# One program in place of two, with half of the tokens ahead between the two attentions

**Profile.** The page is one execution under the profiler, slowest core; times in us unless marked ns, Lnnn a source line. Parts: engine busy times, 40 slices in busy tenths (PEclk is TensorE's granted clock), DMA queues, the critical chain, the costliest instruction groups (busy, mean ns, idle before and its releaser), DMA issues. The chain is left out here.

```text
span 202.8 us, 6045 instructions; the slowest of 8 cores (196.7 to 202.8 us)
## 1 busy us (share of the span) xinstructions
PE 171.6 (85%) x2399; PEld 121.8 (60%) x2399; DVE 154.3 (76%) x288; ACT 137.1 (68%) x218; POOL 99.4 (49%) x106
## 2 busy tenths in 40 slices
PE   1997679798599996999989998975979799998674
PEld 1831247475476673677777676953856556665463
DVE  3479988999679999789998988575179666968431
ACT  2125279799679998799998978516708347554572
POOL 0228998596896976979959330017032010202310
PEclk9999789999889999699999999999699759999999
DMA  3799523323323142342331300000000000000001
GB/s 112 218 265 331 131 64 81 80 68 95 82 70 88 49 110 62 75 106 51 94 93 29 81 5 0 3 0 13 3 0 0 0 3 2 3 3 0 2 3 52
DMA packets 11723, 12.81 MB, mean 63 GB/s; under 512 B 3056, under 2 KB 8848, under 8 KB 11568
## 3 DMA queue, kind: packets, MB, share of 16 engines
q1 hardware_dynamic: 11552, 12.17, 23.1%
q10 hardware_dynamic: 144, 0.26, 0.4%
HBM read 4.82 MB, written 0.26 MB: 25 GB/s over the span
## 5 line engine op out<-in xcount | busy, mean ns | idle before, releaser
L957 DVE TENSOR_TENSOR ah_pt_lo<-m_banks,ah_pt_hi 128x1024 f16<-128x1024 f32 x32 | 39.0, 1220 | 5.7 <-ACT ah_pt_hi L756 5.6
L949 DVE TENSOR_REDUCE ah_neg_max<-m_banks 128x2 bf16<-128x1024 f32 x32 | 38.9, 1214 | 1.4 <-PE m_banks L607 1.2
L748 ACT ACTIVATE m_banks<-m_banks 128x1024 f32<-128x1024 f32 x32 | 32.6, 1020 | 5.6 <-PE m_banks L568 5.5
L756 ACT ACTIVATE ah_pt_hi<-m_banks 128x1024 f16<-128x1024 f32 x32 | 32.8, 1025 | 0.9
L634 PE MATMUL m_banks<-ah_v_hi,ah_pt_hi 128*128 128x65 f16 x256 | 27.6, 198 | 0.3 <-DVE ah_heads_out L966 0.3
L635 PE MATMUL m_banks<-ah_v_lo,ah_pt_hi 128*128 128x64 f16 x256 | 27.4, 195 | 0.0
L636 PE MATMUL m_banks<-ah_v_hi,ah_pt_lo 128*128 128x65 f16 x256 | 27.3, 196 | 0.0
L634 PEld LDWEIGHTS m_banks<-ah_v_hi,ah_pt_hi 128*128 128x128 f16 x256 | 23.6, 99 | 5.7 <-issue 5.5
L593 PE MATMUL m_banks<-ah_cross 128*128 128x128 f16 x256 | 20.3, 224 | 5.9 <-DMA ah_cross<-ah_rot_lo 5.9
L636 PEld LDWEIGHTS m_banks<-ah_v_hi,ah_pt_lo 128*128 128x128 f16 x256 | 24.0, 99 | 0.0
L635 PEld LDWEIGHTS m_banks<-ah_v_lo,ah_pt_hi 128*128 128x128 f16 x256 | 24.0, 100 | 0.1
(11 more groups left out here) (219 smaller groups left out, 416.7 us busy)
## 6 DMA issues: line engine op xcount, KB each, us to landing
ah_sin_part<-ah_qk_full SPq DMA_DIRECT2D x48, 64.0 KB, 2.1
ah_cross<-ah_rot_hi SPq DMA_DIRECT2D x32, 64.0 KB, 2.0
ah_cross<-ah_rot_lo SPq DMA_DIRECT2D x32, 64.0 KB, 2.0
p_w_raw<-in_w_a SPq DMA_DIRECT2D x1, 1152.0 KB, 9.4
aw_cos<-in_cos SPq DMA_DIRECT2D x2, 256.0 KB, 5.3
aw_sin<-in_sin SPq DMA_DIRECT2D x2, 256.0 KB, 6.5
aw_wo<-in_wo_a SPq DMA_DIRECT2D x1, 512.0 KB, 8.9
p_w_raw<-in_w_a SPq DMA_DIRECT2D x2, 192.0 KB, 5.0
```

What stands on the lines that cost most here:

```text
L748: act.activation(turned[:, u % 2, :, :, :], turned[:, u % 2, :, :, :], ACT.Exp).then_inc(exp_ready, 1)
L756: act.activation(pt_hi[:, u, :, :, :], turned[:, u % 2, :, :, :], ACT.Copy).then_inc(pt_hi_ready, 1)
L949: dve.tensor_reduce(neg_max[:, u, :], scores[:], AX.X, ALU.max, negate=True).then_inc(max_ready, 1)
L957: dve.tensor_tensor(pt_lo[:, u, :, :, :], turned[:, u % 2, :, :, :], pt_hi[:, u, :, :, :], ALU.subtract).then_inc(pt_split, 1)
```

**Old kernel.**

| | before |
|---|---|
| median of 3 runs | 203.82 us |
| the profiled execution's own time | 204.64 us |
| its span on the slowest core | 202.8 us |
| spans of the 8 cores | 196.7 to 202.8 us |
| busy: TensorE matmul / VectorE / ScalarE / GpSimd | 85% / 76% / 68% / 49% |
| mean granted TensorE clock by core | 0.949 to 0.981 |

**Task.**

```python
x = x + attn_a(layernorm(x))   # 16 heads of 64, rotary + Fourier term, softmax, output projection
x = x + ffn(layernorm(x))      # weights binarized: mean |w| of a row * sign(w); hidden 512, exact gelu
x = x + attn_b(layernorm(x))   # 16 heads of 8, in chunks of 128 tokens, plus attention to the
                               # (causal) chunk means of keys and values
x = x + ffn(layernorm(x))      # the same weights again

def _binarize(w):
    alpha = jnp.mean(jnp.abs(w), axis=1, keepdims=True)
    return alpha * jnp.sign(w)
```

**Modification.** The two blocks become one; each function returns its five engine programs, which are run one after the other on each engine. The constants move into the first attention. The order at the end of the first attention and in the first feed forward changes, and the contraction is cut into pieces. The Gelu table load moves behind the copy of half 0, the Exp one ahead of the first masks. Repeats are added in the first pair and between the stages, and some are dropped.

```diff
+class Between:                       # tables, biases and the factor, with semaphores of their own
+    def dve_widen(self, dve):        # in pair 3
+        dve.wait_ge(self.bias_in, 32)
+        dve.tensor_scalar(self.bv_wide[:], self.bv[:].to_broadcast([P, P]), 2.0, None, ALU.mult).then_inc(self.widened, 1)
+    def dve_scale_second(self, dve):
+        dve.wait_ge(self.alpha_summed, 1)
+        dve.tensor_tensor(self.wf["w2"][:], self.alpha.unsqueeze(1).to_broadcast([P, HT, DIM]), self.wf["w2"][:],
+                          ALU.mult).then_inc(self.alpha_taken, 1)
...
 first attention, TensorE
             shift(g, u, True)
             high_products(g, u)
+            if g.first() and u == 0:
+                fill(banks[:, 6, :], 4)
             cross_products(g, u)
...
             def finish():
                 last = at(STEPS - 1)
-                last_output(0, range(SUMMED, A_PAIRS - 1))
+            last_output(0, range(SUMMED, STEPS - 1))
                 turn_last(0)
                 values(last, 2)
+            last_output(0, range(STEPS - 1, STEPS))
                 values(last, 3)
-                last_output(0, range(A_PAIRS - 1, A_PAIRS))
-                last_output(1, range(SUMMED, A_PAIRS - 1))
+            last_output(1, range(SUMMED, STEPS - 1))
                 turn_last(1)
-                last_output(1, range(A_PAIRS - 1, A_PAIRS))
                 f1.norm.pe_turn(pe, 0)
+            last_output(1, range(STEPS - 1, STEPS))
+            fill(banks[:, 5, :], 2)
                 f1.pe_expand(pe, 0)
+            fill(banks[:, 5, :], 2)
...
             def step(g):
+            if not nxt.there():
+                pe.wait_ge(sum_copied, g.sums())
+                pe.wait_ge(ot_copied, g.number - 1)
+                between.pe_value_bias(pe)
+                between.pe_alpha(pe, prep.signs_ready)
                 by_heads(g, 0)
+            if g.first():
+                fill(banks[:, 6, :], 3)
...
                 by_heads(g, 1)
+            if g.first():
+                fill(banks[:, 6, :], 4)
                 if last.there():
                     values(last, 3)
+            if not nxt.there():
+                pe.wait_ge(between.alpha_taken, 1)
+                pe.wait_ge(between.rows_added, 1)
+                project_out(g)
...
-            keep_clock_up(pe, banks[:, 4, :], w_hi[:, 0, Q, :], xt_hi[:], 3)
+        pe.wait_ge(v_copied, 1)
+        fill(banks[:, 6, :], 9)
 first attention, ScalarE
...
+            if half == 0:
+                act.activation(prep.warm[:], ident[:, 0:1], ACT.Gelu)
             f1.norm.act_hi(act, 0)
+        f1.act_gelu(act, 0)
 first attention, VectorE, last pair and end
+                if u == 0 and not nxt.there():
+                    between.dve_scale_second(dve)
+                    between.dve_rows(dve)
...
             probs_lo(at(STEPS - 1), 3)
-            normalise(at(STEPS - 1), 1)
             dve.wait_ge(x_added, STEPS - SUMMED)
             add_last(0)
             f1.norm.dve_moments(dve, 0)
+        normalise(at(STEPS - 1), 1)
             f1.norm.dve_apply(dve, 0)
+        f1.norm.dve_lo(dve, 0)
             add_last(1)
             f1.norm.dve_moments(dve, 1)
-            f1.norm.dve_lo(dve, 0)
             f1.norm.dve_apply(dve, 1)
 feed forward
-    def pe_contract(self, pe, n):
+    def pe_contract(self, pe, n, pieces=range(HT)):
-        pe.wait_ge(self.gelu_ready, HT * n + HT)
...
+        for j in pieces:
+            pe.wait_ge(self.gelu_ready, HT * n + j + 1)
 the rest, TensorE
             def begin():
+            f1.pe_contract(pe, 0, range(0, 3))
                 f1.norm.pe_turn(pe, 1)
-                mean_of_second_weights()
-                fill(bank[6], 2)
+            f1.pe_contract(pe, 0, range(3, HT))
+            fill(bank[5], 2)
                 f1.pe_expand(pe, 1)
-                pe.wait_ge(alpha_taken, 1)
-                f1.pe_contract(pe, 0)
-                value_bias()
-                f1.pe_contract(pe, 1)
-                pe.wait_ge(bv_steps, 3)
-                fill(bank[5], 4)
+            fill(bank[5], 2)
+            f1.pe_contract(pe, 1, range(0, 3))
                 norm.pe_turn(pe, 0)
+            f1.pe_contract(pe, 1, range(3, HT))
+            fill(bank[5], 3)
                 project_items(0, 0)
                 project_items(0, 1)
-                norm.pe_turn(pe, 1)
                 project_items(0, 2)
                 project_items(0, 3)
+            norm.pe_turn(pe, 1)
                 project_v(0)
-                pe.wait_ge(f1.summed, 2)
-                fill(bank[7], 9)
+            fill(bank[7], 7)
 the rest, ScalarE
             def begin():
-                act.activation(warm[:], ident[:, 0:1], ACT.Gelu)
                 f1.norm.act_hi(act, 1)
-                f1.act_gelu(act, 0)
                 f1.act_gelu(act, 1)
-                act.activation(warm[:], ident[:, 0:1], ACT.Exp)
                 norm.act_hi(act, 0)
+            act.activation(warm[:], ident[:, 0:1], ACT.Exp)
                 mask_items(0, 0)
                 mask_items(0, 1)
-                norm.act_hi(act, 1)
                 mask_items(0, 2)
                 mask_items(0, 3)
+            norm.act_hi(act, 1)
                 value_columns(0)
 the rest, VectorE
             def begin():
-                dve.wait_ge(alpha_summed, 1)
-                dve.tensor_tensor(wf["w2"][:], alpha.unsqueeze(1).to_broadcast([P, HT, DIM]), wf["w2"][:],
-                                  ALU.mult).then_inc(alpha_taken, 1)
-                dve.tensor_copy(unit[:], ident[:]).then_inc(unit_set, 1)
-                widen_value_bias()
                 f1.norm.dve_lo(dve, 1)
...
                 f1.dve_sum(dve, 0)
                 dve.wait_ge(f1.summed, 1)
                 norm.dve_moments(dve, 0)
-                value_rows()
                 norm.dve_apply(dve, 0)
+            norm.dve_lo(dve, 0)
                 f1.dve_sum(dve, 1)
```

More of the change, by code:

```diff
@@ L347, in first_attention @@
+def first_attention(nc, ctx, raw, d, x_all, ident, minus_half, banks, wa, wf, wb, f1, between):
     w_hi, w_lo, wo, cos, sin, four = (wa[k] for k in ("w_hi", "w_lo", "wo", "cos", "sin", "four"))
@@ new lines, in first_attention, with __init__, ahead, there @@
+    sum_ready = s.sem("sum_ready")
+    sum_copied = s.sem("sum_copied")
+    x_added = s.sem("x_added")
+    last_added = s.sem("last_added")
+    consts_set = s.sem("consts_set")
+    class Step:
+        def __init__(self, number):
+            self.number = number
+        def ahead(self, by):
+            return Step(self.number + by)
+        def there(self):
+            return 0 <= self.number < STEPS
+        def first(self, n=1):
+            return self.number < n
+        def at(self, n):
+            return self.number == n
+        def sums(self):
+            return self.number - SUMMED
+        def par(self):
+            return self.number % 2
@@ new lines, in first_attention, with projected, at, run @@
+    MOVES = 16 * 4
+    EARLY = 2
+    def projected(g, kind):
+        return early.get((g.number, kind), side)
+    def at(n):
+        return Step(n)
+    partner_rows = [(h * A_HEAD + half * A_HEAD // 2, slice(h * A_HEAD + 1 - half, (h + 1) * A_HEAD, 2))
+                    for h in range(HQ) for half in range(2)]
+    def run(eng, step):
+        for n in range(STEPS):
+            step(at(n))
+    def output_columns(g):
+        t = g.number % TILES
+        return slice(t * P, (t + 1) * P)
@@ L605, in score @@
                 for h in range(HQ):
                     rows = slice(h * A_HEAD, (h + 1) * A_HEAD)
-                    done = pe.matmul(scores[:, h, :], rot_hi[rows, par, 0, q], rot_hi[rows, par, 1, :], start=True,
-                                     stop=True)
-                done.then_inc(scores_ready, 1)
-            def by_heads(g, u):
-                shift(g, u, True)
-                high_products(g, u)
-                cross_products(g, u)
-                to = g if u < 2 else g.ahead(1)
-                if to.there():
-                    score(to, (u + 2) % 4)
-                shift(g, u, False)
@@ new lines, in high_products, with cross_products @@
+                    pe.matmul(turned[:, u % 2, h, j, :], rot_hi[rows, par, 1, j * P:(j + 1) * P],
+                              rot_hi[rows, par, 0, q], start=False, stop=False, skip_group_check=True)
+        def cross_products(g, u):
+            par = g.par()
+            q = slice(u * P, (u + 1) * P)
+            if u == 0:
+                pe.wait_ge(stack_in[0], MOVES * (g.number + 1))
+                pe.wait_ge(stack_in[1], MOVES * (g.number + 1))
+            for h in range(HQ):
+                for j in range(TILES):
+                    done = pe.matmul(turned[:, u % 2, h, j, :], cross[:, par, 1, h, j * P:(j + 1) * P],
+                                     cross[:, par, 0, h, q], start=False, stop=False, skip_group_check=True)
+            done.then_inc(products_ready, 1)
@@ new lines, in score @@
+        def score(g, u):
```

(190 more changed lines are left out.)

2140 lines of the change are left out of this document (974 added, 1166 removed).

**Predicted.** The prediction took a chain of short dependent steps between the first feed forward's expansion and the second attention's first scores as the bound. 7.3 - 0.8 + 1.3 = 7.8 us saved gave 196.0 us, range 192.3 to 199.8 us.

**After the run.** Change in run time: -4.2%.

The changed kernel takes 196.43 us (median of 4 runs, 196.2 to 197.88) against 204.78 us for the kernel before on the same chip (median of 4): a ratio of 0.958, 95% interval 0.9528 to 0.9632, or 8.35 us less. The spans of the eight cores were 196.7 to 202.8 us before and are 191.9 to 196.1 us now.

What follows compares the result with a forecast made beforehand.

Steps and rivals of the forecast that it cites:

- The chain: Between the first feed forward's expansion of half 0 and the second attention's first scores: those scores come 7.3 us earlier.
- The intermediate step: Before the second attention's scores: half 0's high part is turned at about 143.5 instead of 150.22, 6.7 us earlier.
- the order at the end of the last pair: End of the first attention: half 0 goes ahead of the last values and their normalisation, about 1 us gained.
- the gelu of half 0: First feed forward: could start at 137.7 instead of 140.35, behind program boundary and table load, 2.7 us gained.
- The last pair's head: First attention: up to 1 us of added VectorE and 1.3 us of TensorE work, perhaps 0.8 us on the path.
- The clock: TensorE's second dip, 0.50 from 160 us: shorter pauses save half of what it costs, 1.3 us.

**Why the prediction was right, and which of its steps were not.**

The forecast was 196.0 us (192.3 to 199.8), faster; measured were 196.43 us. The main cause is the shorter chain between the two attentions. From the last exponentials of the first attention to the first of the second it took 32.0 us and takes 25.2 us (medians of the cores), and behind it the second attention runs at TensorE's full clock, 40.0 us to the end in place of 43.3. Against both stands a first attention that was 2.3 us longer in the profiled executions; of this 1.2 us is found on every core.

**The chain, 7.3 us forecast: about right.** On the slowest cores, counted from the last exponentials, the first scores came 30.4 us later before (127.38 to 157.76) and come 23.6 us later now (130.92 to 154.47): 6.8 us. That core, like all the others, had some lower clock in this chain before (0.83 and 0.74 from 140 to 148 us) and has none now, which is part of the 6.8 us. The intermediate step, that the second attention's half 0 is turned and copied 6.7 us earlier, came out so (22.8 against 16.1 us behind the last exponentials), and so did the 1 us from the order at the end of the last pair (first expansion 10.0 and now 8.9 us behind them). The half microsecond that is missing lies behind it: the forecast had the scores 7.0 us behind that copy, because VectorE would be less in the way of the masks; they came 7.5 us behind it before and 7.4 us now, so that step gave 0.1 us and not 0.6.

**How the chain was divided: wrong.** The prediction gave 2.7 us to the gelu of half 0, which started at 140.35 us though its input was there at 137.7. The trace of the kernel before already spoke against it: that gelu ended at 142.28 us, and the contraction that needs it began at 143.96 us. With that gelu alone moved ahead of the boundary the kernel before did not get faster but 0.5% slower (ratio 1.0011 to 1.0094): the gelu was over 5.3 us before the contraction, and the boundary opened later because ScalarE came to it later. What was waited for in the kernel before stood in VectorE's timeline, here with the matmul that waited for it:

```profile
140.06 0.69 DVE L1761 TENSOR_TENSOR m_w<-m_banks,m_w 128x512 f32<-128x512 f32 x1 [1.68 <-PE m_banks L1415]
140.67 0.58 DVE L1763 CAST b_unit<-m_ident 128x128 bf16<-128x128 f32 x1
141.18 1.17 DVE L1729 TENSOR_SCALAR b_bv_wide<-b_bv 128x128 f32<-128x128 f32 x1
141.86 0.49 DVE L154 TENSOR_TENSOR f_xt_lo<-m_banks,f_xt_hi 128x256 f16<-128x256 f32 x1
...
142.43 0.28 PE L1065 MATMUL m_banks<-f_xt_hi,m_sign 128*128 128x256 f16 x1 [1.97 <-DVE f_xt_lo L154]
```

The factor's multiplication, a cast and the widening of the value bias stand ahead of the low part that the expansion of half 1 needs, and TensorE's order put the contraction of half 0 behind that expansion. Taken back one at a time from the changed kernel, the boundary costs 2.5 us at the full clock and 1.3 us more where the clock falls behind it, the constants 2.3 us, and the contraction in one piece 2.0 us. With the 1.0 us of the order at the end of the last pair, which is read from the two traces and was not taken back alone, that is more than 6.8 us. The terms are not a sum: what one is worth depends on which of the others are there. The gelu shows it best. Alone it was worth nothing, but with the order, the constants and the pieces in place, putting it and its table load behind a boundary costs 2.1 us more than the boundary alone. And these two together bring nearly the whole chain back, 31.1 us from the last exponentials of the first attention to the first of the second, against 32.0 us before. The additional mask buffers and GpSimd's new order were not tested alone.

**The last pair's head, 0.8 us forecast: too small, and not all.** The step from the seventh to the eighth pair grew from 11.6 to 12.8 us, and fell back to 11.7 with the constants taken out. The second pair also grew, from 13.4 to 14.4 us in the median, and this goes with the clock: on the two cores that kept 1.00 through all pairs it took 13.5 and 13.7 us, as it had before (13.3 to 13.6 us on seven of eight cores), and on the three slowest it took 15.0 to 15.9 us at 0.91 to 0.97. It was 14.3 us without the new repeats of the first pair, so they are not the reason. What brings the dips to this pair stays open, and it may be only where they fell in one execution: the kernel before with its gelu moved had 13.8 us there. That run's first attention was also 1.9 us longer than that of the kernel before, with the same program up to there, so of the 2.3 us only the 1.2 us of the last pair are shown to be the change's.

**The clock, 1.3 us forecast: half of what came.** In the kernel before the clock fell at the head of the second attention, to 0.50 from 160 us on the slowest core, and the forecast counted half of what that costs. The dip was gone on all 8 cores. In the kernel before one core (core 3) had been spared by chance, and its stretches show what the clock alone is worth:

```profile
156.00:160.00 4.00, 4.00 (x77) 2.99 (x75) 3.15 (x11) 2.83 (x6) 0.23 (x2) 1.00 0.02 4
160.00:164.00 4.00, 4.00 (x71) 2.75 (x63) 3.24 (x7) 2.99 (x7) 0.65 (x4) 1.00 0.00 2
```

That core needed 40.6 us for the last stretch, the others up to 43.4. So of the 3.3 us about 2.7 are the clock, and 0.6 are the pieces of the second feed forward's contraction (with the contraction in one piece it took 40.6 us at the full clock). Without any repeats between the attentions the stretch took 43.1 us again. The Trainium skill, in "TensorE: Matmul & The Clock Gate", section "What's actually happening", says that the clock is set by how busy TensorE has been recently, at one of two levels. With that the traces of the changed kernel agree: without the repeats TensorE was busy for 1.07 of the 4 us ahead of the dip, with them for 2.93 of the 4 us at the same place, and the clock stayed at 1.00. The traces of the kernel before show that the busy time at that place is not all that decides: on the slowest core, where the clock fell, and on core 3, where it did not, it was 2.44 of the 4 us ahead of the first exponentials.

So the forecast of 7.8 us against 8.35 measured owes its closeness to misses that cancel, and that is luck. In the median core the chain gave 6.8 us (7.3 forecast), the first attention lost 2.3 us (0.8 forecast) and the last stretch gave 3.3 us (1.3 forecast, all of it for the clock). The term on which the most weight lay was about right in size and wrong in what made it up.

**What to carry to other kernels.**

Before an operation that starts late is counted as a cost, look at who consumes it and when: a gelu moved until it ended 5.3 us before its consumer was worth nothing by itself (and 2.1 us once its consumer could follow it), while short constants on VectorE, ahead of a value that the next expansion needed, were worth 2.3 us. In a stage of short dependent steps, put constants into an earlier stage even when it is nearly full (1.1 us paid there, 2.3 us saved here), let a contraction follow its inputs piece by piece (2.0 us), and have no boundary at which TensorE must wait for all engines (2.5 us, and 1.3 more where the clock falls). Repeats belong where TensorE would stand still just ahead of a dense stretch: the 18 between the attentions cost nothing there and held 3.1 us (40.0 against 43.1 us), though nine at the end of a looser chain had not held the clock before. In the first pair of this kernel no gain from them was seen.

**What the runs showed that I had not expected.**

- What a boundary between two programs costs depends on what stands around it, since every engine waits for the last one to come. In the trace before, TensorE was idle for 0.32 us between its last matmul of one and its first of the next; with the gelu moved ahead of that boundary it was 1.43 to 1.85 us, and with the boundary put back into the changed kernel 2.31 us. What it cost the kernel before was not measured alone.
- A pause of 2.31 us brought the clock down on five cores of eight and left it up on three; the kernel before kept it up on one of eight at the head of the second attention. The same program gives both, so a stretch's cost is read from all cores, not from the slowest.
- Switching ScalarE's tables took 1.28 us, and the next operation began 1.30 us after the load had begun (147.43 to 148.73 us). The Trainium skill, in "ScalarE: Activation LUTs", section "What ACT_TABLE_LOAD costs", states 1.283 us for the load and 1.38 us more for a drain. The load agrees; of the drain this trace shows nothing, and the measurement decides here.
